# Later and denser placement of the filter products, and the merge one addition further forward, in the last block of a four-layer convolution kernel

**Profile.** How to read it: one execution, slowest core, us unless ns; L and a number is a source line. 1 busy time by engine, 2 the same in 40 slices (tenths; PEclk the granted TensorE clock), 3 DMA queues, 4 the chain that set the end, 5 groups by cost and what they waited for, 6 DMA issues and landing times. The chain is left out here.

```text
span 6128.0 us, 65574 instructions
## 1 busy us (share of the span) xinstructions
PE 5095.8 (83%) x18918; PEld 2697.3 (44%) x18918; DVE 4663.4 (76%) x9303; ACT 2865.1 (47%) x5259; POOL 3193.2 (52%) x2880
## 2 busy tenths in 40 slices
PE   5889888888888888888888878889897965787875
PEld 2343343433433433433433367767674751222222
DVE  3879789888788888788799957566674247898986
ACT  2545455555555555555555533333333243545544
POOL 3656566666566666566577601111101027888885
PEclk7999999999999999999999999999898998999997
DMA  8999999999999999999999931230304032111112
GB/s 277 393 393 401 386 381 404 381 379 410 370 393 409 385 378 409 373 388 398 380 396 405 380 104 55 83 106 33 132 3 163 1 83 58 52 37 50 39 48 110
DMA packets 508430, 1535.89 MB, mean 251 GB/s; under 512 B 53060, under 2 KB 121668, under 8 KB 504139
## 3 DMA queue, kind: packets, MB, share of 16 engines
q0 software_dynamic: 341760, 1243.27, 52.4%
q1 hardware_dynamic: 166314, 288.42, 14.3%
HBM read 1358.25 MB, written 166.16 MB: 249 GB/s over the span
## 5 line engine op out<-in xcount | busy, mean ns | idle before, releaser
L293 POOL DMA_INDIRECT patch<-table,idx x2304 | 2188.4, 950 | 1309.5 <-DVE blend L545 839.8
L437 PE MATMUL bank<-cols,wdc_sb 128*128 128x512 f32 x4608 | 2411.6, 606 | 51.7 <-ACT cols L319 44.9
L545 DVE SCALAR_TENSOR_TENSOR bank<-patch,wgt,bank 128x256 f32<-128x256 f32 x4608 | 1911.2, 482 | 523.2 <-ACT bank L310 487.2
L310 ACT ACTIVATE bank<-patch,wgt 128x256 f32<-128x256 f32 x2304 | 1017.3, 469 | 1540.1 <-DMA patch<-table,idx 1449.7
L424 PEld LDWEIGHTS bank<-ident,blend 128*128 128x128 f32 x4608 | 580.3, 143 | 1830.9 <-DVE blend L545 1194.7
L424 PE MATMUL bank<-ident,blend 128*128 128x128 f32 x4608 | 946.3, 288 | 430.7 <-DVE blend L545 425.8
L545 DVE SCALAR_TENSOR_TENSOR blend<-patch,wgt,bank 128x256 f32<-128x256 f32 x2304 | 996.0, 473 | 0.0
L1801 DVE SCALAR_TENSOR_TENSOR total<-vslot,total 128x1024 f32<-128x1024 f32 x672 | 772.7, 1213 | 115.1 <-PE vslot L1610 95.5
L1728 POOL TENSOR_TENSOR acc<-tmpg,acc 128x1024 f32<-128x1024 f32 x320 | 746.1, 2362 | 168.7 <-ACT tmpg L1687 168.5
L437 PEld LDWEIGHTS bank<-cols,wdc_sb 128*128 128x128 f32 x4608 | 710.1, 194 | 80.8 <-issue 79.5
L319 ACT ACTIVATE cols<-bank 128x512 f32<-128x512 f32 x1152 | 668.4, 580 | 88.9 <-PE bank L424 87.7
(11 more groups left out here) (220 smaller groups left out, 5524.1 us busy)
## 6 DMA issues: line engine op xcount, KB each, us to landing
table<-turned SPq DMA_DIRECT2D x256, 256.0 KB, 9.7
patch<-table,idx POOLq DMA_INDIRECT x2304, 14.0
raw<-kept SPq DMA_DIRECT2D x128, 256.0 KB, 6.1
x<-xr POOLq DMA_DIRECT2D x64, 512.0 KB, 4.1
yv<-parts SPq DMA_DIRECT2D x384, 64.0 KB
xin<-x SPq DMA_DIRECT2D x32, 512.0 KB, 13.4
xin<-raw SPq DMA_DIRECT2D x32, 512.0 KB, 17.9
xr<-raw SPq DMA_DIRECT2D x32, 512.0 KB, 5.4
```

The source lines that it names most:

```text
L293: nc.gpsimd.indirect_dma_start(out=patch[:, J % PRING, :], out_offset=None, in_=table[b], in_offset=bass.IndirectOffsetOnAxis(ap=idx[:, q ...
L310: nc.scalar.activation(acc[J % ARING], patch[:, J % PRING, 0:C], ACT.Copy, scale=wgt[:, q % 2, t, k, 0:1]).then_inc(s_mul, 1)
L437: mm = nc.tensor.matmul(obank[oh][:, :], wdc_sb[:, h, k, oh * P:(oh + 1) * P], cols[:, S % CRING, h, :], start=(k == 0 and h == 0), stop=( ...
L545: nc.vector.scalar_tensor_tensor(out=blend[:, (J + i) % BRING, :] if corner == 3 else so_far, in0=patch[:, (J + i) % PRING, corner * C:(co ...
```

**Old kernel.**

- Time, median of 3: 6135.86 us
- Profiled execution, its own time: 6129.78 us
- Span of the profile: 6128.0 us
- PE busy, whole span: 5095.8 us (83%)
- DVE busy, whole span: 4663.4 us (76%)
- ACT busy, whole span: 2865.1 us (47%)
- POOL busy, whole span: 3193.2 us (52%)
- First and last start of the merge's additions: 5158.5 us, 6059.1 us

**Reference program.**

```python
y = jnp.einsum('bphxy,pch->bpcxy', y, w3) + b3[None, :, :, None, None]
y = jax.nn.relu(_bn_paths(y, g3, be3))
s = jnp.sum(y, axis=1) + x          # 32 paths are summed
x = _bn_nchw(s, g4, be4)
...
conv_out = lax.conv_general_dilated(xf, conv_w, ...) + conv_b   # 3 taps along the pixels
def step(carry, xi):
    e = ALPHA * xi + (1.0 - ALPHA) * carry
    return (e, e)
...
return conv_out + ema + x
```

**Patch.** The first filter product stands behind V unit 14 (counted from 0) in place of 9, and the products are spread over 27 units in place of 32, so that the last one stays at unit 39. A scan stands 3 units behind its job's last product in place of 4. GpSimd's merge stands ahead of the addition of G unit 3 in place of 4, thus behind one addition of the new tile in place of two; in tile 1, VectorE's moments of the first tile move with it from unit 10 to unit 9.

```diff
-MERGE_AT = CH + 2
+MERGE_AT = CH + 1
 STATS_AT = (6, 7, 8, 9)
-FILTER_FROM, FILTER_OVER, SCAN_LAG = 9, 32, 4
+FILTER_FROM, FILTER_OVER, SCAN_LAG = 14, 27, 3
```

**Predicted.** VectorE was taken to set the block's pace. A shorter stall gains 4 us a tile, 3.3 net after GpSimd's chain and denser products; over 15 tiles 50 us, so 6086 us, 8 times in 10 between 6060 and 6110.

**Effect.** New time over old: 0.9934, so faster.

The kernel after the change takes 6093.62 us (median of 4 runs, 6087.37 to 6095.67); the kernel before, run beside it, 6135.22 us. The ratio is 0.9934, with a 95% interval of 0.9923 to 0.9946: 41.6 us less. The profiled execution after took 6095.04 us, with a span of 6093.2 us.

What follows compares the result with a forecast made beforehand.

Steps and rivals of the forecast that it cites:

- VectorE sets the pace, and the idle stretch is what can be saved: Each tile of the block: VectorE takes 58.6 us, 52.5 of gapless work and 6.05 idle, caused by GpSimd's merge.
- A shorter stall at ScalarE's ring takes the old one's place: Ahead of V unit 12: ScalarE's two-tile ring waits for GpSimd's addition behind the merge; about 2 us of 6.05 stay.
- What is given back behind the stall: Rest of each tile: GpSimd's 51.1 us chain and denser products cut the gain from 4 to 3.3 us.
- the shortened stall: VectorE's idle stretch in each tile: about 2 us of 6.05 stay, a gain of 4 us a tile.
- denser products and GpSimd's chain: Each tile: products at 0.59 a unit instead of 0.50, and GpSimd's 51.1 us chain close behind, give some gain back.
- One time in its sum: GpSimd behind the merge: G unit 3 is added by 5526.3, from a merge end at 5523.9 plus 2.3 us.
- The way to the other side: Whole tile: ring stall as long as the old, TensorE late by about 0.7 us a tile; 6146 us; slower: 0.03.

**Why the prediction held, and which term of it was mis-sized.**

The forecast was 6086 us with a range of 6060 to 6110; the chip gave 6093.62, a ratio of 0.9934. The main cause of the gain is that TensorE no longer waits for GpSimd's merge ahead of the first filter product. Before, that wait was 4.26 us in an ordinary tile and left VectorE, which was busy for the rest of the tile, idle for 6.05 us; after, the block's waits of TensorE for the merge fell from 73.9 us to 8.4, and VectorE's waits for TensorE from 95.5 us to 60.8.

**VectorE sets the pace, and the idle stretch is what can be saved.** Right as a reading of the tile before: 52.5 us of work and 6.05 us of idle time. After the change VectorE is no longer alone. In one tile after it, GpSimd works from the start of the merge at 5511.20 us to 5548.35 with one gap of 0.24 us. The shares of the chain of waits in the page after are

```profile
issue 9%; POOL 6%; PE 0%; ACT 0%; DMA 0%; SPq 0%; DVE 0%; POOLq 0%; ACTq 0%; DVEq 0%
```

and GpSimd's part was 2% before. This chain is weak evidence: with only the filter products moved GpSimd's part was 2% again, in a kernel about as fast (6098.67 us). That GpSimd, with 20 additions and a merge, paces the tile from the merge to its middle, and VectorE behind it, is a reading of the timelines that no run tested by itself.

**A shorter stall at ScalarE's ring takes the old one's place.** (The ring is the two buffer tiles that ScalarE fills and GpSimd empties.) Right in place, in order and in size. The forecast said that unit 12 of the tile's 42 would be the one to wait and that about 2 us would stay; the trace has stretches of 1.88 to 2.54 us ahead of unit 12. Moving only the merge gave 34.3 us, moving only the filter products 31.8 us, and both together 38.6 to 41.6 us. The halves don't add, since both waits hang on the same merge and lie over each other: with only the merge moved TensorE waited 2.0 us a tile for the merge and 1.2 us in all for ScalarE, with only the products moved not at all for the merge until the last tile, and up to 2.7 us at the ring, two units later, ahead of unit 14. By these runs it is enough to move the products.

**What is given back behind the stall.** This is the term that was mis-sized. The forecast took 4 us a tile for the shortened stall, gave back 0.7 for denser products and GpSimd's chain, and counted 15 tiles. In VectorE's timelines 14 tiles have the long stretch. In them it fell from 86.1 us in all to 31.9, 3.9 a tile; the block's other waits of VectorE for TensorE rose from 9.4 us to 28.9, so 1.4 a tile were given back, twice the forecast. That leaves 34.7 us, where the forecast had 50. The 6.6 us of the scans, told below, which it didn't have, cover a part of the difference by luck. (One time in its sum, 5523.9 + 2.3 = 5526.3, is 0.1 us too high; nothing hangs on it.)

In an ordinary tile after the change the pieces behind the first stretch sum to 1.76 us. Two things stand behind such pieces. The first is GpSimd's speed: with the ring of two held in bf16, where an addition takes 2.14 us in place of 2.36, the kernel was 22 us faster, more than twice the 10 us expected of it; VectorE's waits for TensorE fell from 58.5 us to 44.9, and 5.7 us more were saved in one of its own instructions that stands still beside GpSimd (last section). The second is TensorE's clock behind the new wait of 2.6 us, which the forecast reckoned only for the old wait. In another tile the filter products behind the wait took 1.91 and 1.77 us in place of 1.02, and VectorE stood still for 1.76 us more:

```profile
5460.19 0.39 PE L1610 MATMUL abank<-yv,wl 128*128 128x512 bf16 x1 [2.62 <-ACT tmpg L1687]
...
5463.75 1.91 PE L1624 MATMUL fbank<-total,diag 128*128 128x512 f32 x2
...
5466.73 1.77 PE L1624 MATMUL fbank<-total,diag 128*128 128x512 f32 x2
...
5466.98 1.23 DVE L1801 SCALAR_TENSOR_TENSOR total<-vslot,total 128x1024 f32<-128x1024 f32 x1 [1.76 <-PE vslot L1610]
```

With the products started at unit 11 and spread over 30 units, one product ran inside the wait, TensorE's idle stretch was 1.77 us, the mean granted clock of 5160 to 5965 us was 0.99 of 2.4 GHz in place of 0.95, and the kernel took 6072.18 us, 58.3 less than before, against the 38.6 to 41.6 of the whole change. VectorE waited 17.1 us less for TensorE than in the whole change (41.4 in place of 58.5). So about 1.2 us a tile is the price of thick products, a late start and the half-speed stretch together; these three aren't priced apart, and that the wait itself brings the clock down is argued from the order of the rows.

The Trainium skill's page "TensorE: Matmul & The Clock Gate" (HAM oscillation) says that a loop that makes TensorE wait in each round pays for the return from half clock in each round. The trace before agrees, with 2.07 us for the product behind the 4.26 us wait against 1.02.

**Left out of the forecast.** VectorE's scan of the first job waited 2.20 us in the three tiles that process an image's last tile, 6.6 us in all. It waited again when only the merge was moved and didn't when only the products and scans were, so the scans' new place takes it away. By the program's order it waits there for ScalarE's statistics, although the profile names TensorE; that reading is argued, no run took the statistics away.

**The way to the other side**, the ring's stall as long as the old one, didn't come about: 1.88 to 2.54 us against 6.05. How far the ring matters the run with four bf16 tiles shows: 6052.65 us, with TensorE's wait for ScalarE at 0.2 us in place of 36.8. The part of the depth alone, beyond that of the faster additions, is about 19 us, taken across two sets of runs. In the profiled executions VectorE's waits for TensorE fell from 44.9 us to 15.1 by it, and 12.3 us of that were lost again in the instruction that stands still beside GpSimd.

**What to carry to other kernels.**

When a wait is taken off an engine with a fixed order, follow the producer's delay down the next buffer that links them: here 4.3 us of merge came back as a 2 us stall through a ring of two tiles. A ring of four took it away; faster additions of GpSimd alone only shortened it (32.1 us to 24.9 in all). Where several changes relieve the same delay, their gains don't add (34, 32 and about 40 us together). Independent work started inside the remaining wait (one filter product at unit 11, and the others thinner) took 17 to 20 us less than the same work put safely behind it.

**What the runs showed of the hardware.**

GpSimd's addition of 128x1024 took 2.36 us with f32 operands and 2.14 to 2.15 us with one operand in bf16.

A VectorE instruction on one column, with both inputs in SBUF, stood at times for as long as GpSimd added without a gap. After the change, the instruction of line 1785 took between 0.15 and 5.09 us. Its longest, in VectorE's timeline:

```profile
5411.81 5.09 DVE L1785 TENSOR_TENSOR seq_begin<-total,seq_coef 128x1 f32<-128x1 f32 x1
```

and GpSimd's timeline of the same stretch:

```profile
5393.69 23.20 POOL L1728 TENSOR_TENSOR acc<-tmpg,acc 128x1024 f32<-128x1024 f32 x10
```

GpSimd's ten additions end at 5416.89, the VectorE instruction at 5416.90. In the kernel with four ring tiles it took 5.66 us and ended at 5618.42, GpSimd's ten additions at 5618.41. VectorE's additions of line 1801, one input in PSUM, went on at 1.14 us beside GpSimd. At other times the instruction of line 1785 got through at the end of one addition: in the second profiled execution of the changed kernel it stood from 5409.73 us to 5410.18, inside nine additions without a gap from 5393.89 to 5414.79. What decides between the two isn't shown.

In one execution of each kernel the eight instructions of line 1785 took 6.3 us in all before the change and 6.9 after it, so they are no part of its gain. With only the merge moved they took 11.7 us, with only the products moved 2.0, with the two-tile ring in bf16 1.2, with four bf16 tiles 13.5. A long stand isn't bound to a place: of the two executions of the changed kernel one had it at 5411.81 us and the other at 5867.13. It blurs comparisons of some 10 us.

The Trainium skill's page "SBUF — State Buffer" (Who interferes with whom) says that a VectorE instruction with two SBUF inputs contends with a GpSimd instruction that reads SBUF, and that the shared port pair is an exclusive lock. The trace agrees on who contends. The stand of 5.09 us lasted over the boundaries of GpSimd additions of 2.3 us each, up to the first gap; the one of 0.45 us did not.
